# Exponential biases of a pair in two 128x2 operations, six warming products, and new engine orders in a graph, LSTM and attention kernel

## The diff under test

The bias of a pair of batches is computed by two `tensor_tensor` operations on 128x2 columns, now two jobs, `mx` (subtract) and `mb` (add), with a semaphore between them; before, each batch had one `tensor_scalar` on a 128x1 column with two scalar columns. There are six warming matmuls instead of eight. The four orders and the list of PSUM banks are replaced. A step's input product that reads the state's rest now waits for that rest. `MIXED` is empty, so the code that depends on it (`OX`, `ms`, `exp_sum`, `mixT_plus_one`) emits nothing, and no `va` job is given to VectorE.

```diff
-XW:0 XW:1 AGG1:0 AGG1:1 XW:2 HW:0 HW:1 AGG1:2 AGG2:1 AGG2:0 XW:3 XW:4 HW:2 AGG1:3 IHo:0 IRo:0 AGG2:2 IHi:0 AGG1:4
-IRi:0 IHg:0 IRg:0 IHg:1 IRg:1 HW:3 IHo:1 IHi:1 HW:4 IRi:1 IRo:1 AGG2:3 AGG2:4 IHg:2 IHi:2 IHo:3 IRi:2 IHi:3 IRg:2
-IRi:3 IHg:3 IHg:4 IHi:4 IRi:4 FOLD:0 IRg:4 IRg:3 IHo:4 IRo:4 MT:0 IHf:5 IHi:5 IHo:5 IRo:3 IHo:2 IRo:2 IHg:5 HHi:5
+XW:0 AGG1:0 XW:1 XW:2 HW:0 AGG1:1 XW:3 AGG2:0 AGG1:2 XW:4 HW:1 AGG1:3 AGG2:1 AGG1:4 HW:3 HW:2 HW:4 IHg:0 AGG2:2 IHi:0
+IRg:0 IRi:0 IHo:0 IRo:0 IHi:1 AGG2:3 IRi:1 MT:0 IHg:2 IHg:1 IRg:2 FOLD:0 IRg:1 IHi:2 AGG2:4 IRi:2 IHo:1 IRo:1 IHi:3
...
 DVE_ORDER = """
-z1:0 z1:1 gb:0 z1:2 z2:0 z2:1 l2:1 l2:0 z1:3 z1:4 z2:2 wlo:4 l2:2 wlo:6 C:0 z2:3 H:0 HI:0 z2:4 LO:0 C:1 l2:3 l2:4 H:1
+z1:0 gb:0 z1:1 z1:2 z2:0 z1:3 l2:0 z1:4 z2:1 z2:3 z2:2 wlo:4 z2:4 l2:1 wlo:6 l2:2 mix:0 C:0 l2:3 mt:0 HI:0 mask:0
...
-ag2:0 iv:6 ep2:0 rf:6 iv:5 rf:5 sc:4 y2:6 mx:4 st2:6 iv:7 ag2:6 rf:7 ep2:6 y2:5 st2:5 y2:7 iv:4 ag2:5 rf:4 ep2:5 st2:7
-ag2:7 y2:4 ep2:7 st2:4 ag2:4 ep2:4
+y2:3 ag2:2 sc:5 st2:3 mx:5 iv:6 mb:5 rf:6 ag2:3 sc:7 ep2:2 mx:7 y2:6 mb:7 st2:6 iv:4 ag2:6 rf:4 iv:5 ep2:6 rf:5 y2:4
+ep2:3 st2:4 iv:7 ag2:4 y2:5 rf:7 st2:5 ep2:4 ag2:5 y2:7 ep2:5 st2:7 ag2:7 ep2:7
...
 ACT_ORDER = """
-g1:0 g1:1 g1:2 h2:1 h2:0 whi:0 whi:1 whi:2 whi:3 g1:3 Go:0 whi:4 whi:5 h2:2 whi:6 Gi:0 Gg:0 Gg:1 g1:4 TC:0 Gi:1 Go:1
+g1:0 g1:1 h2:0 g1:2 whi:0 g1:3 whi:1 whi:2 whi:3 g1:4 whi:4 h2:1 whi:6 whi:5 h2:2 Gg:0 Gi:0 Go:0 h2:3 Gi:1 TC:0 Gg:2
...
 POOL_ORDER = """
-rs1:4 rs2:1 xb:7 xb:4 rs2:2 rs2:3 nm2:2 rs2:0 nm2:0 rs2:6 nm2:6 rs2:5 rs2:7 rs2:4 nm2:4
+xb:4 xb:5 rs2:1 rs2:0 nm2:0 xb:7 rs2:2 nm2:2 rs2:6 nm2:6 rs2:3 rs2:4 rs2:5 rs2:7 nm2:4
...
-N_WARM = 8
+N_WARM = 6
...
                 if stage == "ex":
-                    act.wait_ge(done["mx"], nth("mx", n))
+                    act.wait_ge(done["mb"], nth("mb", n))
...
                 if stage == "mx":
 
                     dve.wait_ge(done["sc"], nth("sc", n))
-                    dve.wait_ge(done["va"], nth("va", n))
+                    dve.wait_ge(done[by("va", n)], nth(by("va", n), n))
+                    return tt(exp_bias[:, group[0]:group[1]], neg_max[:, group[0]:group[1]],
+                              by_value(group, 0, 1)[:, :, 0], ALU.subtract)
+                if stage == "mb":
+                    dve.wait_ge(done["mx"], nth("mx", n))
+                    return tt(exp_bias[:, group[0]:group[1]], exp_bias[:, group[0]:group[1]],
+                              by_value(group, 0, 1)[:, :, 0], ALU.add)
...
                     for b in range(*group):
-                        row_shift = value[:, b * VW:b * VW + 1]
-                        ins = ts(exp_bias[:, b:b + 1], neg_max[:, b:b + 1], row_shift, row_shift, ALU.subtract,
-                                 ALU.add)
...
                 elif s == 0:
                     pe.wait_ge(done["HI"], nth("HI", *sources(k)))
+                else:
+                    for source in sources(k):
+                        pe.wait_ge(done[by("LO", source)], nth(by("LO", source), source))
```

More of the change, by code:

```diff
@@ L41 @@
 ATTEND = [(0, 2), (2, 4), (4, 6), (6, 8), (8, 10), (10, 12), (12, 14), (14, 16)]
+MIXED = ()
 X_PARTS = GRAPH
@@ L59 @@
 PE_ORDER = """
-XW:0 XW:1 AGG1:0 AGG1:1 XW:2 HW:0 HW:1 AGG1:2 AGG2:1 AGG2:0 XW:3 XW:4 HW:2 AGG1:3 IHo:0 IRo:0 AGG2:2 IHi:0 AGG1:4
-IRi:0 IHg:0 IRg:0 IHg:1 IRg:1 HW:3 IHo:1 IHi:1 HW:4 IRi:1 IRo:1 AGG2:3 AGG2:4 IHg:2 IHi:2 IHo:3 IRi:2 IHi:3 IRg:2
-IRi:3 IHg:3 IHg:4 IHi:4 IRi:4 FOLD:0 IRg:4 IRg:3 IHo:4 IRo:4 MT:0 IHf:5 IHi:5 IHo:5 IRo:3 IHo:2 IRo:2 IHg:5 HHi:5
-HHf:5 HRf:5 HHg:5 HRg:5 HRi:5 HHo:5 HRo:5 IHi:6 IHo:6 IHg:6 IRi:6 IRg:6 IHo:7 IHg:7 IRo:6 IHi:7 IHf:7 IHo:8 IHg:8
-IHi:8 HHg:7 IRg:8 IRi:8 IRo:8 IHg:9 HHi:7 HRg:7 HRi:7 HHf:7 HRf:7 IHi:9 IHf:9 HHo:7 HRo:7 IHo:9 IHo:10 HHi:9 HHo:9
@@ L65 @@
[L65 to L74, removed]
@@ L75 @@
-VAL:7 OUT:0 AT:6 SCORE:7 KQ:4 AT:5 AV:6 VAL:4 AV:5 SCORE:4 AT:7 OUT:6 OUT:5 AV:7 AT:4 OUT:7 AV:4 OUT:4
+XW:0 AGG1:0 XW:1 XW:2 HW:0 AGG1:1 XW:3 AGG2:0 AGG1:2 XW:4 HW:1 AGG1:3 AGG2:1 AGG1:4 HW:3 HW:2 HW:4 IHg:0 AGG2:2 IHi:0
+IRg:0 IRi:0 IHo:0 IRo:0 IHi:1 AGG2:3 IRi:1 MT:0 IHg:2 IHg:1 IRg:2 FOLD:0 IRg:1 IHi:2 AGG2:4 IRi:2 IHo:1 IRo:1 IHi:3
+IHo:2 IRi:3 IHg:3 IRg:3 IRo:2 IHo:3 IHg:4 IHi:4 IRo:3 IHo:4 IHg:5 IRg:4 IHf:5 IHi:5 IRi:4 IHi:6 IHg:6 IRo:4 IHo:5
+IRi:6 IRg:6 IHo:6 IHg:7 IRo:6 HHi:5 HHo:5 HHg:5 HHf:5 HRf:5 HRo:5 HRg:5 HRi:5 IHf:7 HHf:7 HRf:7 IHo:7 HHo:7 HRo:7
@@ new lines @@
+IHi:7 HHi:7 HRi:7 HHg:7 HRg:7 IHi:8 IHo:8 IRi:8 IHg:8 IRg:8 IRo:8 IHo:9 IHf:9 IHf:10 IHg:9 IHo:10 IHi:9 IHg:11 HHo:9
+HHg:9 HHf:9 HHi:9 HRf:9 HRo:9 HRg:9 HRi:9 IHi:11 IRg:11 IRi:11 IHo:11 IRo:11 IHf:12 IHi:10 IHi:12 IHg:10 IHg:12 HHi:10
+HHg:10 HHf:10 HHo:10 HRg:10 HRi:10 HRf:10 HHf:12 HHg:12 HRf:12 HHi:12 HRo:10 HRi:12 HRg:12 IHo:12 IHi:13 IHf:13 HHo:12
+IHg:13 HRo:12 IHo:13 IHo:14 IHi:14 IHg:14 IRg:14 IRi:14 IHg:15 HHg:13 IHf:15 IRo:14 HRg:13 HHi:13 HRi:13 HHo:13 HHf:13
+HRf:13 IHi:15 HRo:13 HHi:15 HHf:15 HRf:15 HRi:15 HHg:15 HRg:15 IHo:15 IHg:16 IHf:16 IHi:16 HHo:15 HRo:15 IHo:16 IHf:17
@@ new lines @@
+IHo:18 IHg:18 IHi:18 IRg:18 IRi:18 IRo:18 HHo:16 HHg:16 HHf:16 IHf:19 IHo:19 HRg:16 HRf:16 HRo:16 HHi:16 HRi:16 IHi:19
+HHf:19 HHi:19 HRi:19 HRf:19 IHg:19 HHg:19 HRg:19 HHo:19 HRo:19 IHi:20 IHi:17 HHf:17 IHg:17 HHg:17 HHi:17 IHg:20 HRf:17
+HRi:17 HRg:17 IHo:17 HHo:17 HRo:17 HHg:20 HRg:20 HHi:20 HRi:20 IHf:20 HHf:20 HRf:20 IHo:20 IHg:21 HHo:20 LNT:1 HRo:20
+LNT:0 IHi:21 LNT:2 LNT:3 IHf:21 IHo:21 HHf:21 HHi:21 HHg:21 HHo:21 HRf:21 HRo:21 HRi:21 HRg:21 XT:1 XT:0 KQ:1 VAL:1
+VAL:0 LNT:7 LNT:6 KQ:0 LNT:5 SCORE:1 LNT:4 XT:2 XT:3 SCORE:0 KQ:2 VAL:2 KQ:3 VAL:3 SCORE:2 AT:1 XT:6 SCORE:3 AT:0 AV:1
@@ L76 @@
+VAL:6 KQ:6 AV:0 XT:4 OUT:1 AT:3 VAL:4 OUT:0 KQ:4 XT:5 AT:2 SCORE:6 SCORE:4 AV:2 VAL:5 AV:3 KQ:5 OUT:2 XT:7 OUT:3 AT:6
+SCORE:5 KQ:7 AV:6 VAL:7 SCORE:7 AT:4 OUT:6 AT:5 AV:4 AV:5 AT:7 OUT:4 AV:7 OUT:5 OUT:7
 """
 DVE_ORDER = """
-z1:0 z1:1 gb:0 z1:2 z2:0 z2:1 l2:1 l2:0 z1:3 z1:4 z2:2 wlo:4 l2:2 wlo:6 C:0 z2:3 H:0 HI:0 z2:4 LO:0 C:1 l2:3 l2:4 H:1
-HI:1 LO:1 C:2 mix:0 fold:0 C:4 C:3 mt:0 H:4 mask:0 HI:4 H:3 LO:4 HI:2 H:2 HI:3 LO:2 LO:3 TI:5 TF:5 C:5 C:6 HI:5 H:5
-HI:6 LO:5 H:6 LO:6 C:8 TI:7 TF:7 HI:8 C:7 H:8 LO:8 HI:7 H:7 LO:7 TF:9 TI:9 C:9 C:11 HI:9 H:9 LO:9 H:11 HI:11 LO:11
@@ L81 @@
[L81 to L85, removed]
@@ L86 @@
-iv:3 ep2:1 iv:0 rf:3 rf:0 mx:6 iv:2 rf:2 y2:3 st2:3 y2:2 sc:5 st2:2 mx:5 ag2:2 ag2:3 y2:0 ep2:2 ep2:3 sc:7 st2:0 mx:7
-ag2:0 iv:6 ep2:0 rf:6 iv:5 rf:5 sc:4 y2:6 mx:4 st2:6 iv:7 ag2:6 rf:7 ep2:6 y2:5 st2:5 y2:7 iv:4 ag2:5 rf:4 ep2:5 st2:7
-ag2:7 y2:4 ep2:7 st2:4 ag2:4 ep2:4
+z1:0 gb:0 z1:1 z1:2 z2:0 z1:3 l2:0 z1:4 z2:1 z2:3 z2:2 wlo:4 z2:4 l2:1 wlo:6 l2:2 mix:0 C:0 l2:3 mt:0 HI:0 mask:0
+fold:0 C:1 H:0 l2:4 C:2 LO:0 HI:1 H:1 LO:1 C:3 HI:2 H:2 HI:3 H:3 LO:2 LO:3 C:4 HI:4 H:4 C:6 LO:4 HI:6 H:6 LO:6 TF:5
@@ new lines @@
+TI:5 C:5 TF:7 H:5 HI:5 LO:5 TI:7 C:7 C:8 HI:7 HI:8 H:8 H:7 LO:8 LO:7 TF:9 TI:9 C:9 C:11 HI:9 H:9 H:11 LO:9 HI:11 LO:11
+TI:10 TF:10 TF:12 C:10 TI:12 C:12 HI:10 H:10 LO:10 HI:12 H:12 LO:12 C:14 H:14 HI:14 LO:14 TI:13 TF:13 C:13 TF:15 TI:15
+HI:13 H:13 C:15 LO:13 HI:15 H:15 LO:15 C:18 HI:18 H:18 LO:18 TF:16 TI:16 C:16 TF:19 HI:16 TI:19 H:16 C:19 LO:16 H:19
+HI:19 LO:19 TF:17 TI:17 C:17 TI:20 H:17 TF:20 C:20 y1:1 y1:0 st1:1 HI:20 H:20 ag1:1 LO:20 ep1:1 st1:0 y1:3 ag1:0 y1:2
+ep1:0 TF:21 TI:21 st1:2 C:21 st1:3 ag1:2 ag1:3 ep1:2 xb:0 ep1:3 H:21 y1:7 y1:6 st1:7 st1:6 sc:1 ag1:6 y1:4 ep1:6 sc:0
@@ L89 @@
+mx:1 mx:0 mb:1 mb:0 st1:4 y1:5 ag1:4 st1:5 ep1:4 ag1:7 ag1:5 ep1:7 ep1:5 xb:6 sc:3 iv:1 mx:3 rf:1 mb:3 sc:2 iv:0 mx:2
+rf:0 y2:1 mb:2 st2:1 ag2:1 y2:0 ep2:1 st2:0 ag2:0 ep2:0 sc:6 sc:4 mx:6 mx:4 iv:2 mb:4 rf:2 iv:3 mb:6 rf:3 y2:2 st2:2
+y2:3 ag2:2 sc:5 st2:3 mx:5 iv:6 mb:5 rf:6 ag2:3 sc:7 ep2:2 mx:7 y2:6 mb:7 st2:6 iv:4 ag2:6 rf:4 iv:5 ep2:6 rf:5 y2:4
+ep2:3 st2:4 iv:7 ag2:4 y2:5 rf:7 st2:5 ep2:4 ag2:5 y2:7 ep2:5 st2:7 ag2:7 ep2:7
 """
 ACT_ORDER = """
-g1:0 g1:1 g1:2 h2:1 h2:0 whi:0 whi:1 whi:2 whi:3 g1:3 Go:0 whi:4 whi:5 h2:2 whi:6 Gi:0 Gg:0 Gg:1 g1:4 TC:0 Gi:1 Go:1
@@ L92 @@
[L92 to L96, removed]
@@ L97 @@
-xt:0 at:1 xt:2 va:0 va:2 kq:2 ex:3 kq:0 xt:6 at:3 nm1:5 kq:6 ex:0 ex:2 at:0 xt:5 nm1:7 at:2 va:5 va:6 kq:5 nm1:4 xt:7
-nm2:1 ex:6 kq:7 xt:4 ex:5 at:6 va:7 kq:4 at:5 ex:7 va:4 nm2:3 at:7 ex:4 at:4 nm2:5 nm2:7
+g1:0 g1:1 h2:0 g1:2 whi:0 g1:3 whi:1 whi:2 whi:3 g1:4 whi:4 h2:1 whi:6 whi:5 h2:2 Gg:0 Gi:0 Go:0 h2:3 Gi:1 TC:0 Gg:2
+Gg:1 h2:4 Gi:2 Go:1 TC:1 TC:2 Gi:3 Gg:3 Go:2 Go:3 TC:3 Gg:4 Gi:4 Go:4 TC:4 Gi:6 Gg:6 Go:6 TC:6 Gf:5 Gg:5 Gi:5 Go:5
+Gf:7 TC:5 Go:7 Gi:7 Gg:7 Gi:8 Gg:8 Go:8 TC:7 TC:8 Gf:9 Gg:9 Gi:9 Gg:11 Gi:11 Go:9 TC:9 Go:11 TC:11 Gg:10 Gi:10 Gf:10
@@ new lines @@
+Gf:12 Gi:12 Gg:12 Go:10 TC:10 TC:12 Go:12 Gg:14 Gi:14 Go:14 TC:14 Gi:13 Gg:13 Gf:13 Go:13 Gf:15 Gi:15 Gg:15 TC:13
+Go:15 TC:15 Gg:18 Gi:18 Go:18 TC:18 Gg:16 Gf:16 Gi:16 Go:16 Gi:19 Gf:19 TC:16 Gg:19 Go:19 TC:19 Gf:17 Gg:17 Gi:17
+Go:17 Gg:20 Gi:20 TC:17 Gf:20 Go:20 TC:20 Gf:21 Gg:21 Gi:21 nm1:1 Go:21 TC:21 xt:1 xt:0 kq:1 va:1 va:0 nm1:3 kq:0 xt:2
```

(97 more changed lines are left out.)

## What the kernel has to compute

```python
h = relu(adj @ (x @ Wg0 + bg0))
h = relu(adj @ (h @ Wg1 + bg1))
for p in 1..4:                      # LSTM over windows of p rows, last state written back
    last = lstm(Wih[p-1], Whh[p-1], bias[p-1], windows_of(h, p))
    h[:, p-1::p] = last
x = layernorm(x + h)
scores = where(adj == 0, -1e9, (Q K^T) * scale + alpha * adj)     # Q, K, V from x
refined = softmax(scores) @ V @ Wo + bo + x
x = layernorm(x + refined + gamma * is_parent * (adj @ refined - refined))
```

## The kernel as it stood

| what | number |
|---|---|
| measured time, median of 3 runs | 121.59 us (121.55 to 122.14) |
| profiled execution, its time and its span | 121.96 us, 120.2 us |
| busy: PE, VectorE, ScalarE, GpSimd | 107.8, 96.5, 81.3, 30.7 us |
| chain that ended last, by engine | PE 54%, DVE 22%, DMA 9%, ACT 4% |
| of it, the line of the exponential biases (L722) | 2.4% |
| L722 | 16 operations of 128x1, 265 ns median each |
| granted TensorE clock, mean of the core | 0.985 |

### Profiler output for the unedited kernel

How to read it: one execution, slowest core, us unless ns; L and a number is a source line. 1 busy time by engine, 2 the same in 40 slices (tenths; PEclk the granted TensorE clock), 3 DMA queues, 4 the chain that set the end, 5 groups by cost and what they waited for, 6 DMA issues and landing times.

```text
span 120.2 us, 2275 instructions; the slowest of 8 cores (118.0 to 120.2 us)
## 1 busy us (share of the span) xinstructions
PE 107.8 (90%) x703; PEld 95.2 (79%) x703; DVE 96.5 (80%) x329; ACT 81.3 (68%) x184; POOL 30.7 (26%) x56
## 2 busy tenths in 40 slices
PE   6999779999999999999999999999679999997600
PEld 2689777998887788999999999999659989885300
DVE  0154509999899997798997996898979999999950
ACT  4024598697865766777767958675697799986150
POOL 0000299000000000000000000000689855466681
PEclk9999999999999999999999999999999999999995
DMA  3894994000000000000000000000000000102122
GB/s 88 201 267 147 349 378 192 5 0 0 0 0 5 5 0 0 0 0 0 5 0 0 0 0 5 0 0 0 0 5 3 0 0 3 46 5 91 49 80 87
DMA packets 3612, 6.07 MB, mean 50 GB/s; under 512 B 528, under 2 KB 2064, under 8 KB 3472
## 3 DMA queue, kind: packets, MB, share of 16 engines
q1 hardware_dynamic: 3312, 5.77, 16.1%
q10 hardware_dynamic: 288, 0.15, 0.4%
HBM read 4.87 MB, written 1.05 MB: 49 GB/s over the span
## 4 chain that ended last, share of the span: by engine, by line
PE 54%; DVE 22%; DMA 9%; ACT 4%; SPq 3%; issue 3%; POOL 2%; POOLq 0%; DVEq 0%
PE bank L745 53%; DMA x<-inputs 9%; DVE stats L413 3%; DVE h1T L733 3%; DVE exp_bias L722 2%; DVE h1T L712 2%; DVE x L700 2%; DVE y L737 2%; SPq L442 2%; ACT gate L578 2%; DVE moments L416 1%; DVE whh_lo L682 1%; POOL rstd L499 1%; SPq L436 1%; DVE x_sb L688 1%
## 5 line engine op out<-in xcount | busy, mean ns | idle before, releaser
L578 ACT ACTIVATE gate<-bank,gate_bias 128x256 f32<-128x256 f32 (+2 forms) x78 | 39.7, 564 | 15.0 <-PE bank L745 14.6
L499 POOL TENSOR_TENSOR rstd<-rstd,neg_half 128x2 f32<-128x2 f32 x16 | 11.4, 712 | 70.3 <-DVE rstd L421 70.3
L745 PE MATMUL bank<-state_hi,wih_hi 128*128 128x256 f32 (+2 forms) x78 | 26.0, 335 | 1.3 <-issue 1.3
L745 PE MATMUL bank<-state_hi,wih_lo 128*128 128x256 f32 (+2 forms) x78 | 25.5, 330 | 0.0
L745 PE MATMUL bank<-state_lo,wih_hi 128*128 128x256 f32 (+2 forms) x78 | 23.9, 336 | 0.2 <-DVE state_lo L648 0.2
L745 PEld LDWEIGHTS bank<-state_hi,wih_hi 128*128 128x128 f32 x78 | 14.7, 188 | 2.8 <-issue 1.6
L745 PE MATMUL bank<-hidden_hi,whh_hi 128*128 128x256 f32 (+2 forms) x48 | 15.0, 324 | 0.9 <-DVE hidden_hi L676 0.9
L745 PEld LDWEIGHTS bank<-state_lo,wih_hi 128*128 128x128 f32 x78 | 14.1, 189 | 1.8 <-DVE state_lo L648 0.7
L745 PEld LDWEIGHTS bank<-state_hi,wih_lo 128*128 128x128 f32 x78 | 14.7, 188 | 1.0
L745 PE MATMUL bank<-hidden_hi,whh_lo 128*128 128x256 f32 (+2 forms) x48 | 14.5, 312 | 0.0
L745 PE MATMUL bank<-hidden_lo,whh_hi 128*128 128x256 f32 (+2 forms) x48 | 12.8, 318 | 0.0
(11 more groups left out here) (92 smaller groups left out, 228.7 us busy)
## 6 DMA issues: line engine op xcount, KB each, us to landing
x<-inputs SPq DMA_DIRECT2D x4, 256.0 KB, 10.3
x_sb<-inputs SPq DMA_DIRECT2D x1, 1024.0 KB, 14.9
out<-y SPq DMA_DIRECT2D x8, 128.0 KB, 2.0
weight_xT_sb<-inputs SPq DMA_DIRECT2D x3, 256.0 KB, 5.0
attnT<-inputs SPq DMA_DIRECT2D x3, 256.0 KB, 10.6
third_sb<-inputs SPq DMA_DIRECT2D x1, 576.0 KB, 11.6
weight_xT_sb<-inputs SPq DMA_DIRECT2D x1, 192.0 KB, 3.0
first_sb<-inputs ACTq DMA_DIRECT2D x1, 128.0 KB, 3.2
```

Source lines behind the costliest of these rows:

```text
L499: ins = tt(columns_of, columns_of, neg_half[:, 0:b - a], ALU.pow)
L578: act.activation(gate_tile(n, gate), gate_psum(n, gate), ACT.Tanh, bias=gate_bias[:, w:w + 1], scale=(1.0 if gate == GG else 0.5) * (1.0 i ...
L745: return nc.tensor.matmul(dst, lhsT, rhs, start=start, stop=stop)
```

## A guess before measuring

Weight loads bound the kernel until about 15.6 us, then PE, then VectorE from the first layer norm; 1.4 (biases) + 0.4 (start) + 0.3 (end) = 2.1 us off 121.59 gave 119.5 us, 8 chances in 10 for 117.9 to 121.4.

## Measured

The edit cost 3.3% of the run time.

The changed kernel takes 125.35 us (median; 125.01 to 126.08) against 121.57 us before: ratio 1.0334, 95% interval 1.0289 to 1.0379. It is 3.3% slower, where 119.5 us was forecast.

A forecast was written before the change was run, and what follows sets the result against it.

The forecast's parts named there:

- VectorE is the limit in the attention, so the 1.4 us that the biases save there are saved: Attention, VectorE's stage: eight bias pairs at 0.36 - 0.18 us each were to save about 1.4 us on the path.
- The new head of the orders fills part of PE's 1.27 us of idling: Before the first LSTM product: AGG1:4, HW:3 and HW:4 moved ahead could fill PE's 1.27 us idling; 0.4 us counted.
- Two warming products fewer cost nothing, since the work behind them waits for loads: Kernel start: 0.8 us less of 3.25 us warming, ahead of work waiting for loads anyway; counted as no change.
- At the end the last pair gains 0.3 us: Kernel end: the last GpSimd normalisation no longer follows three queued roots and the last pair is ScalarE's; 0.3 us saved.
- The strongest way to a slower kernel: PE waits about 1.5 us for HW:4 and MT, attention holes eat the biases' gain: 122.6 us; slower by over 0.5%: 0.14.

## Afterwards

### Why the prediction was wrong

The main cause of the 3.3% is TensorE's clock, lost in two places where the new order lets PE stand idle, on some of the eight cores at a time; the slowest core sets the time. With eight warming products, the second graph projection put back ahead of the first aggregation, and idle products in the hole behind the LSTM, the changed kernel was 1.2% slower than before in place of 3.3%: those three mends are worth 2.6 of 4.0 us. The last 1.4 us are read as the order itself, from the traces.

- **VectorE is the limit in the attention, so the 1.4 us that the biases save there are saved.** This step failed. The pair's two 128x2 operations do last 0.16 us each, as I sized them from neighbours, and VectorE's work from the attention's first transpose to the end fell from 33.22 to 31.63 us. But the way from that transpose to the last output product got only 0.9 us shorter on cores with a full clock (32.5 to 31.6 us), with the new orders having their part in it, and the end took those back (see below). PE, which I had left out, was nearly as full as VectorE: busy for 5.93 of the 6.00 us between 96 and 102 us in the old kernel. In the new one it is busy for 22.58 of the 22.70 us from 88.6 to 111.3 us, and ScalarE waits only 0.3 us for the biases, where it waited 1.6 us. With the new biases in the old orders, the second half one job behind the first, ScalarE waited 2.6 us, that way took 33.6 us, and the kernel took 0.9% longer. So an engine that is busy all the time in one window of 6 us is not shown to be the only limit.
- **The new head of the orders fills part of PE's 1.27 us of idling.** I counted 0.4 us of gain from an idle time that the profile had on the slowest core alone; the other seven had 0.07 us or none there. On the median core the first LSTM product came 3.8 us later, 2.7 us of it for 24 products moved ahead. The rest, 1.1 us, came from waits for loads and for VectorE, and from products at half pace. With the three mends about 0.5 us of it is left.
- **Two warming products fewer cost nothing, since the work behind them waits for loads.** Wrong in both kernels: in the old one, six instead of eight alone cost 0.7%; in the new one, eight instead of six gave back 1.0 of the 3.3 points. I treated the warming as time in front of a wait and did not ask what PE's activity there does to its clock.
- **At the end the last pair gains 0.3 us.** Wrong in sign: from the last output product's start to the end it is 6.5 us before and 7.4 us after (core 0), 0.9 us longer. The normalisations end 0.2 us later. The rest is that the stores are issued in the order of a GpSimd job list in which pair 4, still normalised late, now stands ahead of two others, one of them done 0.9 us before it: three stores are issued one behind the other, the last 0.8 us after the last normalisation, where it followed at once.
- **The strongest way to a slower kernel** was a wait of PE for HW:4 and for MT, and holes in the attention, ending at 122.6 us. PE did not stall in the LSTM (busy 59.91 of 60 us from 20 to 80 us on every core). The hole was real: 1.79 and 0.42 us on every core, behind the LSTM. Its price was too low by what the clock adds: 1.3 to 1.7 us on the four cores on which the granted clock fell to 0.5. Idle products that compute nothing, put into the hole, kept the clock at 1.00 on all cores and brought the ratio from 1.033 to 1.025.
- **The remaining 1.4 us.** With all three mends the attention's first transpose comes at 81.5 us on the median core, and 79.8 us before; from there on both need 39 us. About 0.5 us is the opening. The rest, some 1.1 us, follows from the counts: between the first LSTM product and this transpose PE is busy throughout, for 63.5 us after and 65.1 us before (medians), although 2.7 us of graph products had left the stretch. 22 LSTM products now stand behind the transpose on which the whole attention waits, where 30 did, so 8 more stand ahead of it. Of the 39 us, 0.9 us were gained up to the last output product and lost in the stores. This is read from the traces; neither an order with the transpose put forward nor one with the stores in the old order was run.

One exchange of two jobs shows the mechanism in the smallest form. In the old kernel, the first aggregation put ahead of the second projection made PE wait twice for 0.52 us. Six cores ended 0.8 us later or less, but two ran some 32 products at half pace, up to 13 us, and ended at 122.7 and 123.2 us: 3.2% for the whole kernel. Undoing the same exchange in the changed kernel gave nothing (ratio 1.033), since in its profile the clock fell behind the LSTM on five cores. So the two losses can't be added up, and no single one of them is "the" loss.

The Trainium skill (TensorE: Matmul & The Clock Gate, section Part 1: The HAM clock gate) says that the clock is set by how busy PE has been recently, and that the hardware's watch on it "doesn't reset when your kernel starts". The traces agree as far as they show it: the clock rows fall behind idle time, to 0.51, and cores with the same instructions and the same hole differ, four of eight falling. That the watch's phase is what picks the cores was not tested.

### What to carry to other kernels

Read an order's change for where it puts a wait of PE, above all in the first ten microseconds and at the seam of two stages: on some cores two early waits of 0.5 us cost 3 us more through the clock, and a wait of 1.8 us behind the LSTM 1.3 to 1.7 us more, and with eight cores the slowest one nearly always has it. Look at the idle times of all cores before counting one as slack. Price a shorter operation on an engine by what waits for its result and by how full the next engine is, not by the engine's busy share. When a job list also sets the order of the stores, keep the pair that is ready last at its end. If a seam's wait can't be avoided, products on zeros that end before the awaited data comes can keep the clock: here the awaited transpose started no later than without them.
